# Two-layer transformer tower: wide banks for the content products, another order of transfers, and a quarter of the gelu experts' low parts on VectorE

## The diff under test

The four half banks of PSUM (two "ring", two "context") become two wide tensors with the same halves as views. Content products of the preparation go to these wide ones, even heads to ring, odd heads to context, so the two score banks carry the position products only. Waits are added where ring and context are next used, and ten matmuls whose result is not read are added after the second and third edge products. VectorE's split of the input waits for one event fewer. The tables of the rotation for the next sequence are loaded in the sequence before, and the rope tables are loaded after the eleventh content transfer and not before the fourth. In the gelu experts the low part of rounds 1, 5, 9, ... is made by VectorE.

```diff
--- before.py
+++ after.py
@@ -280,8 +280,8 @@
 
 
         S = [ctx.enter_context(nc.psum_tensor(f"scores{i}", [P, T], F32)) for i in range(2)]
-        R = [ctx.enter_context(nc.psum_tensor(f"ring{i}", [P, HALF], F32)) for i in range(2)]
-        C = [ctx.enter_context(nc.psum_tensor(f"context{i}", [P, HALF], F32)) for i in range(2)]
+        ring_wide, context_wide = (ctx.enter_context(nc.psum_tensor(name, [P, T], F32)) for name in ("ring", "context"))
+        R, C = ([wide[:, j * HALF:(j + 1) * HALF] for j in range(2)] for wide in (ring_wide, context_wide))
 
         def f(ap):
 
@@ -352,6 +352,14 @@
         threshold, inverse = ([cut[:, k + i, :] for i in range(2)] for k in (14, 16))
         chosen, beyond = cut[:, 18, :], cut[:, 19, :]
         all_rows = cut[:, 20, 0:1]
+
+        def lo_by_vector(name, n):
+
+            return name == "E" and n % 4 == 1
+
+        def lows_until(name, n, vector):
+
+            return sum(lo_by_vector(name, m) == vector for m in range(n + 1))
 
         def apart_until(m):
 
@@ -716,6 +724,11 @@
                 mix_out(pe, range(NC))
 
 
+        def keep_context_busy(pe, times):
+
+            for k in range(times):
+                nc.tensor.matmul(C[1][:], posw_hi[:, 0, 0:P], k1[:, half(k % 2)], start=True, stop=True)
+
         def start_again(names):
 
             for name in names:
@@ -743,7 +756,7 @@
                 self.ring = [s for s in self.steps if s[0] in "TF"]
                 self.slot = {s: k for k, s in enumerate(self.ring)}
 
-                self.wide = [s for s in self.steps if s[0] in "SP"]
+                self.wide = [s for s in self.steps if s[0] in "SP" and (s[0], s[2]) != ("P", 2)]
                 self.turn = {s: k for k, s in enumerate(self.wide)}
 
             def s(self, what):
@@ -770,9 +783,18 @@
                     if kind == "S":
                         eng.wait_ge(self.s(self.scores_read), x + 1)
                     else:
-                        eng.wait_ge(self.s("prep_dve"), 4 * x + (1, 2, 4)[j])
+                        eng.wait_ge(self.s("prep_dve"), 4 * x + (1, 2)[j])
+
+            def wait_content(self, eng, hh):
+
+                if hh == 1:
+                    eng.wait_ge(self.s("v_lo"), H)
+                elif hh > 1:
+                    eng.wait_ge(self.s("prep_dve"), 4 * (hh - 1))
 
             def bank(self, *step):
+                if (step[0], step[2]) == ("P", 2):
+                    return (ring_wide, context_wide)[step[1] % 2]
                 return S[self.turn[step] % 2]
 
             def width(self, x, j):
@@ -784,7 +806,10 @@
                     if after_scores and (kind, x, j) == ("T", 0, 0):
                         after_scores()
                     if kind == "P":
-                        self.wait_wide(pe, self.turn[(kind, x, j)])
+                        if j == 2:
+                            self.wait_content(pe, x)
+                        else:
+                            self.wait_wide(pe, self.turn[(kind, x, j)])
                         prepare(x, j, self.bank(kind, x, j)).then_inc(self.s("prep"), 1)
                     elif kind == "S":
                         self.wait_wide(pe, self.turn[(kind, x, j)])
@@ -795,7 +820,12 @@
                         make_values()
                     elif kind == "F":
                         self.wait_slot(pe, self.slot[(kind, x, j)])
+                        if x == 0:
+                            pe.wait_ge(self.s("prep_dve"), 4 * (H - 1))
                         fix(x, R[self.slot[(kind, x, j)] % 2]).then_inc(self.s("scores"), 1)
+                        if x in (1, 2):
+                            pe.wait_ge(self.s("prep_dve"), 4 * H)
+                            keep_context_busy(pe, (8, 2)[x - 1])
                     elif kind == "T":
                         k, w = self.slot[(kind, x, j)], self.width(x, j)
                         self.wait_slot(pe, k)
@@ -811,6 +841,8 @@
                         last = 4 * (x % 2) + 3 if self.causal else NC - 1
                         if m == 0 and self.name == "D" and self.woven:
                             pe.wait_ge(sem("A_mix_copied"), 2)
+                        if m == 0 and self.name == "B":
+                            pe.wait_ge(self.s("prep_dve"), 4 * H)
                         if m == 0:
                             pe.wait_ge(self.s("v_hi"), 1 if self.name == "D" else H)
                             pe.wait_ge(self.s("v_lo"), 1 if self.name == "D" else H)
@@ -851,8 +883,13 @@
 
                 @block.sync
                 def _(sp):
-                    for dst, src in ((turn_cos, "rot_cos"), (turn_sin, "rot_sin")):
-                        sp.dma_start(dst[:], t[src]).then_inc(sem("rot_loaded"), 16)
+                    def load_tables(names, done):
+
+                        for dst, src in zip((turn_cos, turn_sin), names):
+                            sp.dma_start(dst[:], t[src]).then_inc(done, 16)
+
+                    if seq == 0:
+                        load_tables(("rot_cos", "rot_sin"), sem("rot_loaded"))
                     sp.wait_ge(sem("kept"), 80)
                     for dst, src in ((k2_more, k2), (k2_late_more, k2_late)):
                         sp.dma_start(f(dst[0:D]), f(src[0:D])).then_inc(sem("B_copied2"), 16)
@@ -882,11 +919,11 @@
                         sp.wait_ge(sem("B_prep_turn"), 2 * hh + 2)
                         copy(b_q2_late[hh][D:P, :], b_q2[hh][D:P, :])
 
-                    sp.wait_ge(sem("B_prep_dve"), 4 * H - 2)
-                    for dst, src in ((turn_cos, "rope_cos"), (turn_sin, "rope_sin")):
-                        sp.dma_start(dst[:], t[src]).then_inc(sem("rope_loaded"), 16)
                     for n in range(3, H * NC):
                         content_of(n)
+                        if n == NC + 3:
+                            sp.wait_ge(sem("B_prep_dve"), 4 * H - 2)
+                            load_tables(("rope_cos", "rope_sin"), sem("rope_loaded"))
                         if n == NC:
                             sp.dma_start(f(c_lo.rearrange("p k n -> p (k n)")), kept["qk_lo"]).then_inc(sem("C_loaded"), 16)
 
@@ -902,6 +939,7 @@
                         sp.wait_ge(sem("C_out"), 2)
                         sp.dma_start(fm2[0:D, :], t["xT"][seq + 1:seq + 2].rearrange("o d t -> (o d) t"))\
                           .then_inc(sem("x_loaded"), 16)
+                        load_tables(("rot_cos", "rot_sin"), sem("rope_loaded"))
 
                     sp.wait_ge(sem("M_down"), 2 * NQ)
                     sp.wait_ge(sem("M_by_token"), 1)
@@ -923,9 +961,10 @@
                         sp.wait_ge(sem("A_mix_copied"), 2)
                         sp.wait_ge(sem("E_down"), NG + 1)
                         bring_mix(sp)
-                    sp.wait_ge(sem("rot_loaded"), 32)
+                    if seq == 0:
+                        sp.wait_ge(sem("rot_loaded"), 32)
                     sp.wait_ge(sem("M_loaded"), 48)
-                    sp.wait_ge(sem("rope_loaded"), 32)
+                    sp.wait_ge(sem("rope_loaded"), 64 if more else 32)
                     sp.wait_ge(sem("C_loaded"), 16)
                     sp.wait_ge(sem("E_loaded"), 48)
                     if more:
@@ -942,9 +981,11 @@
                     def hidden_lo(name, rounds):
 
                         for n in range(rounds):
+                            if lo_by_vector(name, n):
+                                continue
                             pool.wait_ge(sem(f"{name}_hi"), n + 1)
                             if n:
-                                pool.wait_ge(sem(f"{name}_lo"), n)
+                                pool.wait_ge(sem(f"{name}_lo"), lows_until(name, n - 1, False))
                             if n >= SPLIT:
                                 pool.wait_ge(sem(f"{name}_down"), n - SPLIT + 1)
                             nc.gpsimd.tensor_tensor(probsT[:, 1, n % SPLIT, :], hidden[:, n % 3, :],
@@ -1072,7 +1113,7 @@
 
                     turn(xn, sem("x_turned"))
                     keep_busy(7)
-                    pe.wait_ge(sem("B_fm"), 4)
+                    pe.wait_ge(sem("B_fm"), 3)
                     pe.wait_ge(sem("padded"), 1)
                     def prepare_b(hh, k, bank):
                         hi, lo = (qkw_hi, qkw_lo) if k == 2 else (posw_hi, posw_lo)
@@ -1205,7 +1246,8 @@
                     def down(name, m, per_half, weights):
 
                         j, q = m // per_half, m % per_half
-                        pe.wait_ge(sem(f"{name}_lo"), m + 1)
+                        vector = lo_by_vector(name, m)
+                        pe.wait_ge(sem(f"{name}_lo_vector" if vector else f"{name}_lo"), lows_until(name, m, vector))
                         mm(C[j][:], weights[:, q, :], probsT[:, 0, m % SPLIT, :], start=(q == 0), stop=False,
                            skip_group_check=True)
                         if name == "E" and q == 0:
@@ -1681,7 +1723,8 @@
 
                     def hidden_free(name, n):
                         if n >= 3:
```

(20 more changed lines are left out.)

## The computation

```python
# relative attention: 4 heads of 16 features
q = (x @ Wq + bq); k = (x @ Wk + bk); v = (x @ Wv + bv); p = pe @ Wpos
content_score = einsum('bshd,bthd->bhst', q + u_bias, k)
pos_score = rel_shift(einsum('bshd,thd->bhst', q + v_bias, p))
attn = softmax((content_score + pos_score) / sqrt(D))
ctx = einsum('bhst,bthd->bshd', attn, v) @ Wout + bout
...
# gelu experts: 8 experts of 256 hidden features, gates w_dense of the two best
for e in range(E):
    h = gelu(xf @ W1[e] + b1[e], approximate=False)
    out = out + w_dense[:, e:e + 1] * (h @ W2[e] + b2[e])
```

## The kernel as it stood

| | |
|---|---|
| time, median of three runs | 2116.76 us (2116.47 to 2118.14) |
| profiled execution | 2118.36 us, span 2116.6 us |
| mean granted TensorE clock | 0.838 |
| TensorE busy | 1615.6 us (76%) |
| VectorE busy | 1563.5 us (74%) |
| ScalarE busy | 1176.3 us (56%) |
| GpSimd busy | 494.1 us (23%) |
| `L950` on GpSimd, both expert layers | 224 x 1299 ns, 291.0 us |
| `L1711` on VectorE, all four forms | 32 x about 1.22 us |

### Profiler output for the unedited kernel

One profiled execution on the slowest core, in us unless ns is written; L12 is line 12 of the kernel. 1 busy time (PEld: TensorE's weight loads), 2 busy tenths in 40 slices (PEclk: granted clock), 3 DMA queues, 4 the chain that ended last, 5 costly groups with the idle time before them and its releaser, 6 DMA issues. The chain is left out here.

```text
span 2116.6 us, 22644 instructions
## 1 busy us (share of the span) xinstructions
PE 1615.6 (76%) x7488; PEld 1161.1 (55%) x7488; DVE 1563.5 (74%) x2684; ACT 1176.3 (56%) x2066; POOL 494.1 (23%) x366
## 2 busy tenths in 40 slices
PE   4579888874868978874787987887487897887078
PEld 2358656633547856651555875664255685665054
DVE  5279886787468977778656988778846798767864
ACT  3147464574636737456463755556654573745647
POOL 5220101510541000421082000050145101024107
PEclk9779888887978979877886997898787897988588
DMA  7340200020042010003005020001103302001000
GB/s 288 95 115 12 92 1 6 21 102 28 6 99 65 23 76 1 6 29 111 10 11 144 19 95 1 6 17 64 70 0 79 89 11 90 1 1 60 1 10 6
DMA packets 33849, 103.58 MB, mean 49 GB/s; under 512 B 9114, under 2 KB 17628, under 8 KB 30253
## 3 DMA queue, kind: packets, MB, share of 16 engines
q1 hardware_dynamic: 32672, 99.07, 15.2%
q10 hardware_dynamic: 1053, 3.01, 0.4%
HBM read 67.27 MB, written 9.31 MB: 36 GB/s over the span
## 5 line engine op out<-in xcount | busy, mean ns | idle before, releaser
L836 DVE TENSOR_TENSOR probsT<-ring,probsT 128x512 fp32r<-128x512 f32 (+3 forms) x512 | 323.0, 637 | 94.8 <-ACT probsT L830 93.9
L830 ACT ACTIVATE probsT<-ring 128x512 fp32r<-128x512 f32 (+3 forms) x512 | 284.4, 557 | 183.3 <-PE ring L805 181.8
L805 PE MATMUL ring<-columns_sb,probs 128*128 128x128 f32 x1856 | 316.1, 288 | 60.4 <-ACT probs L1512 31.6
L950 POOL TENSOR_TENSOR probsT<-probs,probsT 128x512 fp32r<-128x512 f32 x224 | 291.0, 1299 | 185.4 <-ACT probsT L1343 168.8
L805 PEld LDWEIGHTS ring<-columns_sb,probs 128*128 128x128 f32 x1856 | 233.3, 147 | 145.1 <-DVE probsT L836 49.9
L1356 ACT ACTIVATE probs<-scores,nmax 128x1024 f32<-128x1024 f32 (+7 forms) x256 | 236.6, 924 | 72.9 <-DVE nmax L1593 72.9
L1593 DVE TENSOR_REDUCE nmax<-scores 128x1 f32<-128x1024 f32 (+7 forms) x256 | 252.2, 987 | 12.6 <-PE scores L1169 7.0
L505 POOL TENSOR_TENSOR st<-st,exponents 128x8 f32<-128x8 f32 (+2 forms) x36 | 53.9, 1500 | 755.9 <-DVE st L1875 358.9
L818 PE MATMUL context<-probsT,v_pad 128*128 128x512 f32 x448 | 199.9, 447 | 0.0
L1343 ACT ACTIVATE probsT<-probs 128x512 fp32r<-128x512 f32 x224 | 141.5, 632 | 87.8 <-PE context L1213 51.1
L821 PE MATMUL context<-probsT,v_pad 128*128 128x512 f32 x448 | 171.8, 384 | 5.9 <-DVE probsT L836 5.9
(11 more groups left out here) (403 smaller groups left out, 3695.2 us busy)
## 6 DMA issues: line engine op xcount, KB each, us to landing
region<-kept_m_hi SPq DMA_DIRECT2D x4, 2304.0 KB, 11.8
region<-kept_e_hi SPq DMA_DIRECT2D x4, 2048.0 KB, 9.4
region<-kept_m_lo SPq DMA_DIRECT2D x4, 1536.0 KB, 6.6
a_gate<-in_gateT SPq DMA_DIRECT2D x12, 512.0 KB, 3.5
halves<-in_gateT SPq DMA_DIRECT2D x12, 512.0 KB, 4.4
q_late<-q SPq DMA_DIRECT2D x16, 256.0 KB, 4.1
region<-kept_e_lo SPq DMA_DIRECT2D x4, 1024.0 KB, 4.8
region<-region SPq DMA_DIRECT2D x12, 256.0 KB, 4.5
```

Source lines behind the costliest of these rows:

```text
L805: ins = nc.tensor.transpose(R[k % 2][:, chunk(a)], probs[:, x % 2, a, chunk(j)], ident[:])
L830: nc.scalar.activation(probsT[:, 0, m % SPLIT, w:HALF], R[k % 2][:, w:HALF], ACT.Copy)\
L836: nc.vector.tensor_tensor(probsT[:, 1, m % SPLIT, w:HALF], R[k % 2][:, w:HALF], f(probsT[:, 0, m % SPLIT, w:HALF]), ALU.subtract).then_inc ...
L950: nc.gpsimd.tensor_tensor(probsT[:, 1, n % SPLIT, :], hidden[:, n % 3, :], f(probsT[:, 0, n % SPLIT, :]), ALU.subtract)\
```

## A guess before measuring

The prediction took both stages to be short of a buffer or an engine, not of TensorE: 2116.8 - 20 (preparation) - 28 (gelu experts) = 2069 us, with some waits coming back 2072 us, range 2053 to 2096.

## Timing with the edit

Run time went down by 2.6%.

| | before | after |
|---|---|---|
| time, median | 2117.45 us (2116.47 to 2121.15, 4 runs) | 2063.71 us (2058.55 to 2066.70, 4 runs) |
| ratio, 95% interval | | 0.9741 (0.9717 to 0.9764) |
| profiled execution, span | 2118.36, 2116.6 us | 2063.43, 2061.6 us |
| mean granted TensorE clock | 0.838 | 0.859 |
| block of the second sequence | 509.1 us | 496.4 us |

The last two lines are taken between GpSimd's instructions in the timelines (memset of `ones_stack`, first memset of `q_late`, first low part, `L505`, which is `L513` after). The change saves 53.7 us, nearly all in these two stages: about 8.0 us per sequence in the first, 3.1 to 5.1 us in the second.

The account below looks back on a forecast made before the run.

Parts of the forecast that it names:

- the preparation waits for a bank: Attention preparation: VectorE idles 2.16, 1.61 and 1.92 us for ScalarE's content copy; extra wide banks remove these 5.7 us.
- The other wait that it counted here: Preparation: VectorE's first product waited 2.46 us for a table's transfer, which the earlier load takes away.
- The 5 us per sequence taken for the two together: Preparation: net saving from removing both VectorE waits, after a part lost to TensorE's granted clock of 0.69.
- 7 us per sequence, 28 us in all, for the gelu experts: Gelu experts: moving every fourth low part from GpSimd to VectorE shortens the stage from 46 to 39 us.
- the stage was put at 39 us: Gelu stage after the change: GpSimd 34 us, ScalarE 35 us, TensorE busy 41.15 of 46 us before.
- the slower end: Gelu stage: VectorE's low parts delay hidden products and TensorE's clock falls, 10 us more per sequence: 2137 us; slower, chance 0.03.
- 20 us for the attention: Attention preparation: 5 us saved in each of four sequences.
- 3 us given back: Attention after the preparation: a little of the saving returns as waits, moving the forecast from 2069 to 2072 us.

## Afterwards

### Why the prediction was right in its total and wrong in two of its terms

The main cause of the 53.7 us is three waits taken off the path at once, each worth about the same. Undone one at a time, they cost 17.6 us (low parts all on GpSimd), 16.0 us (content back in the score banks) and 16.8 us (table transfers put back), and the dummy matmuls 2.9 us. The sum, 53.3 us, is nearly the whole gain, which leaves little for the one event fewer in VectorE's split of the input; no run undid that by itself. The forecast was 2072 us, the time was 2063.71.

**Right: the preparation waits for a bank.** The prediction said that VectorE idles 5.7 us per sequence until ScalarE has copied the content, because TensorE may not refill a score bank, and that more banks remove it. After the change 0.60 us of it is left in the fourth sequence. Over all four sequences the waits for this copy fell from 19.0 to 2.6 us, and with the content back in the score banks they were 20.2 us. Before the change that is 4.8 us per sequence; the fourth, which the prediction read, had more than the mean. The other wait that it counted here, 2.46 us for a rotation table, stood in two sequences only and came to 4.3 us in all. The 5 us per sequence taken for the two together were 4.0 us for the banks alone; the rotation tables' share, some 0.6 us per sequence (2.4 us in all), is not clear of noise. In the preparation itself the banks gained more: VectorE reached the last head's content 5.9 us sooner. About 1.9 us are given back. In the fourth sequence the first exponential begins 1.7 us after VectorE has its maximum, since ScalarE waits for GpSimd's sum of the last head (4.16 us) and loads a table (1.28 us); VectorE then idles 3.42 us ahead of the third block, against 2.36 us before.

**Missed: the rope tables ahead of the content transfers.** The prediction counted of the transfers only VectorE's 2.46 us wait for a rotation table, and put the other move at nothing. That other move was the larger term: with the rope tables alone put back ahead of the fourth block's content, the kernel took 2078.08 us, 14.4 us more, and TensorE waited 22.5 us in four waits of up to 6.6 us for that content. Before the change the same four waits were 8.0 us, in a row that the prediction did not use. The shorter preparation brings the need for the content forward while the transfer stays behind a megabyte of tables that nobody needs yet, so the waiting grows. The cost of the old order does not come from the new banks, however. From the start of a block to the end of the scores it took 136.0 us before, 132.0 us with the tables moved but the content in the old banks, 132.0 us with the new banks but the tables not moved, and 128.0 us with both: the two savings add up. (The dummy matmuls, worth about 1.1 us of this stage, are in both of the 132.0 us, so at most that much of the tables' 4.0 us hangs on the banks; this is an estimate.) Both moves of the tables together gave 16.8 us. (The Trainium skill, DMA: Bandwidth & Descriptors, section "Queues, rings and completion order", says that each DMA engine consumes the descriptors of a ring in order. The traces agree: with both table moves undone the content was issued 1.18 us behind the second table and released TensorE 4.99 us later, while the content transfers of 32.5 KB in that run landed 1.8 us after their issue in the median.)

**Mis-sized: 7 us per sequence, 28 us in all, for the gelu experts.** It measured 4.4 us per sequence, 17.6 us in all. The mechanism holds: GpSimd's 1.43 us per low part set the pace, and ScalarE and TensorE were close behind. But the stage was put at 39 us, as if the next limit could be reached: from the first low part to the power operation it took 47.5, 47.8 and 47.9 us before and 44.4, 42.7 and 42.8 us after. Three things are likely in the difference. The ramp at its ends, which the prediction left out, may not shrink: 32 x 1.43 is 45.8 of the 47.5 us. With three engines about level by rates taken from the rows (GpSimd 3 of 4 rounds at 1.43, 1.07 us a round; ScalarE 1.09; TensorE 4.5 products at 0.233 us, 1.05) each waits for the others: GpSimd 9.3 us for ScalarE, VectorE 11.0 us for TensorE, ScalarE 4.5 us for VectorE. And TensorE's clock: in the first sequence its products came at 0.43 and not 0.233 us apart from about 541.4 to 544.8, and that stage, at 0.92 of full clock, took 1.7 us more than the second sequence's at 0.98. How much each is worth wasn't separated. With every second low part on VectorE the kernel took 2059.19 us (2053.72 to 2060.23), 4.5 us less, which is not clear of noise. Counted from the first gate product, the stages of the second and third sequence took 42.9 and 42.5 us, against 44.2 us with a quarter, although GpSimd was then busy only some 21 us of each. So at a quarter GpSimd still held the stage up a little, and the rest of the missing gain lay with the other engines' waits for each other.

**Not priced: the dummy matmuls.** The prediction took them for filling idle time and gave them no price. They hold up TensorE's clock: in the 15 us that begin 30 us into each block the granted clock was 0.89 to 0.97 with them and 0.52 to 0.63 without, so that without them TensorE ran much of this stretch at the lower of its two levels (1.2 and 2.4 GHz). Yet little time hangs on it, presumably because TensorE often waits for other engines there. Without them the kernel took 2066.65 us (ratio 0.9758, 0.9742 to 0.9774, beside 0.9741 for the full change), and the start of a block to the end of the scores took 1.1 us more in the mean. A gain of some 3 us is possible but not clear of noise.

**Did not happen: the slower end.** The prediction's way to 2137 us was a fall of TensorE's clock from 0.95 to 0.69 in the denser gelu stage. The granted clock there was 0.92 and 0.98, and VectorE's low parts in the first sequence had no idle time ahead of them (0.0 us).

The forecast took 20 us for the attention and 28 us for the gelu experts, less 3 us given back. With the gelu part undone and all the rest kept, the kernel was still 36 us faster than before (2081.30 against 2117.45 us), and the gelu part was worth 17.6 us. So the attention's term was 16 us too small and the gelu term 10 us too large. The total was close partly by luck, as the two errors offset each other.

### What to carry to other kernels

When a stage becomes shorter, look at every transfer that it starts or that must land in it: its wait can grow at the new pace, and a wait on it in the profile before (8.0 us here) is a term of the sum. A transfer in front of a small urgent one, needed only a stage later, is the first thing to move. And when one engine is relieved, price the stage at the next limit plus its ramps and waits: where three engines were within 5% of each other, some two thirds of the computed gain came here (4.4 of 7 us).

### What the runs showed of the hardware

VectorE's low parts read two operands from SBUF while GpSimd does the same. In the changed kernel they took 0.684 to 1.505 us, median 0.760 (the mean in the first sequence was 0.873); the gate products `L2161`, of the same shape but with one operand in PSUM, never took more than 0.690. With half of the low parts on VectorE, and GpSimd often idle, they took 0.676 to 0.748. The row with the longest, and GpSimd beside it, in the changed kernel:

```profile
550.42 1.50 DVE L2154 TENSOR_TENSOR probsT<-probs,probsT 128x512 fp32r<-128x512 f32 x1
```

```profile
550.10 2.98 POOL L991 TENSOR_TENSOR probsT<-probs,probsT 128x512 fp32r<-128x512 f32 x2 [0.42 <-issue]
```

GpSimd's first of these two began 0.32 us earlier and would end near 551.4 by its mean of 1.30; VectorE ended at 551.92, about half a microsecond behind that. GpSimd's pair took 2.98 us, where its neighbours took 2.73 and 2.72. So the two seem to take turns; that is argued from these times and not tested. The same shows before the change: `L1575`, 128x512 from and to SBUF, took 0.69 us as a rule and 1.64 beside GpSimd's last low parts. The Trainium skill, GPSIMD Engine Reference, section "Specifications", says that GpSimd's SBUF interfaces are shared with VectorE, with contention for VectorE instructions with two SBUF inputs; the 1.505 us beside GpSimd, against at most 0.690 us with one operand in PSUM, agree. What this costs the stage was not measured by itself.
